# Image values as 1,040-byte rows without stored zeros, and probability units transposed in twos, in an early-fusion transformer block

### What does this kernel compute?

```python
h = tok(x, ln_gamma, ln_beta, W, b)              # (32, 16, 192)
h = concatenate([h, txt], axis=1)                # (32, 144, 192)
# attention, on n = layernorm(h)
Q, K, V = n @ W_Q, n @ W_K, n @ W_V              # per head
soft = softmax((Q @ K.T + causal_mask) / sqrt(64))
h = h + concat_heads(soft @ V) @ W_O
# experts, on n = layernorm(h); capacity 864 slots each
p, e = top_k(softmax(n @ Wr), 2); p = p / p.sum()
h = h + sum_over_kept(p * (gelu(n @ w1[e] + b1[e]) @ w2[e] + b2[e]))
```

### What was edited?

- `vimg_d` becomes (tokens, 3, 520): for each of the three heads of a group one stretch of 1,040 bytes, without zeros. The store of zeros in the prologue is gone, and so is its wait. `vi` is set to zero once, and each tile's load fills only the block of 32 partitions that belongs to a head, in three DMAs in place of two. The low and high parts of the image columns stand in another order for this (`pi`), and the product reads `vi` with a stride.
- Values are kept in the natural order of heads. So the weights of V come by one DMA for each block of rows in place of four.
- One transposing DMA handles two units (14 blocks), so there are four for a pair and two semaphores in place of four.
- The text rows of a pair are written to the output by one DMA in place of two (`stored` counts them).
- The hand-written orders of all engines are redone, for the step and for the last one.

```diff
-    vimg_d = nc.dram_tensor("vimg_d", (NI * IT * 3, 2 * H * (DH + 1)), F16, kind="Internal").ap()
+    vimg_d = nc.dram_tensor("vimg_d", (NI * IT, 3, 8 * (DH + 1)), F16, kind="Internal").ap()
...
-                            for n, w in ((0, wq), (1, wk)):
+                            for n, w in ((0, wq), (1, wk), (2, wv)):
...
-                            for g in range(4):
-                                h0 = head_of(3 * g)
-                                sp.dma_start(stage[p0:p0 + k, place, 2 * HD + g * D:2 * HD + (g + 1) * D]
-                                             .rearrange("p (r d) -> p r d", r=3),
-                                             wv[h0:h0 + 5:2, r:r + k, :].rearrange("h m d -> m h d")).then_inc(ld_w[lot], 16)
...
-                sp.wait_ge(c_zv, 1)
-                sp.dma_start(vimg_d.rearrange("(p a) n -> p a n", p=P), zv[:, :].unsqueeze(1).broadcast_to((P, NI * IT * 3 // P, 2 * H * (DH + 1)))).then_inc(zvd, 16)
                 hv = himg_d.rearrange("(p w) n -> p w n", w=4)
                 sp.wait_ge(e_him, 4)
                 sp.dma_start(hv, him[:, :, :]).then_inc(e_st, 16)
                 sp.wait_ge(e_st, 16)
-                sp.wait_ge(zvd, 16)
...
-        vi = sb("vi", [P, 2, 2, 4, 3, DH + 1], F16, att)
+        vi = sb("vi", [P, 2, 3, 2, 4, DH + 1], F16, att)
...
-        pi = pp[:, :, 6, :].rearrange("p n (t m) -> p n t m", t=2)[:, :, :, 0:3 * IT].rearrange("p n t (c r) -> p n t r c", r=3)
+        pi = pp[:, :, 6, 0:6 * IT].rearrange("p n (r t c) -> p n t r c", r=3, t=2)
...
-                wait(pe, f"ptt{u % NPB}", 16 * turns(p, u))
+                wait(pe, f"ptt{u // 2 % 2}", 16 * turns(p, u))
...
-                        pe.matmul(ops[:, z:z + 195], pt[:, u % NPB, 6, :],
-                                  vi[:, j, w, g, :, :].rearrange("p r d -> p (r d)"), start=w == 0, stop=False)
+                        pe.matmul(ops[:, z:z + 195].rearrange("p (r d) -> p r d", r=3), pt[:, u % NPB, 6, :],
+                                  vi[:, j, :, w, g, :], start=w == 0, stop=False)
...
                 wait(sp, "pvd", 8 * (p - 1) + 4 * j + 4)
-                r0 = 3 * (2 * (p - 2) + j) * IT
-                for t in range(2):
-                    sp.dma_start(vi[64 * t:64 * t + 48, j, :, :, :, :].rearrange("k z g r d -> k (z g r d)"),
-                                 vimg_d[r0:r0 + 3 * IT]).then_inc(S[f"vil{j}"], 16)
+                r0 = (2 * (p - 2) + j) * IT
+                for r in range(3):
+                    sp.dma_start(vi[32 * r:32 * r + 32, j, r, :, :, :].rearrange("p z g d -> p (z g d)"),
+                                 vimg_d[r0:r0 + IT, r, :].unsqueeze(0).broadcast_to((2, IT, 8 * (DH + 1)))).then_inc(S[f"vil{j}"], 16)
...
-                    rows_ = vimg_d[3 * r0:3 * (r0 + P)].rearrange("(p r) (g n) -> p r g n", r=3, g=8)
-                    val = v16[:, q, j, :, :, :].rearrange("p z (g r) d -> p (z g) r d", r=3)
+                    val = v16[:, q, j, :, :, :].rearrange("p z (f r g) d -> p r (z f) (g d)", f=2, r=3)
                     for r in range(3):
-                        sp.dma_start(rows_[:, r, :, r * (DH + 1):(r + 1) * (DH + 1)], val[:, :, r, :]).then_inc(S["vst"], 16)
-
-            def turn_p(off, u):
+                        sp.dma_start(vimg_d[r0:r0 + P, r, :].rearrange("p (a n) -> p a n", a=4), val[:, r, :, :]).then_inc(S["vst"], 16)
+
+            def turn_p(off, v):
...
-                n = 7 if isb(p) else 6
-                wait(sp, "pll", 8 * p + u + 1)
+                z = 2 * (v % 2)
+                wait(sp, "pll", 8 * p + 2 * v + 2)
                 if isb(p):
-                    wait(sp, "pli", 8 * (p - 2) + u + 1)
-                wait(sp, "pvd", 8 * p + u + 1 - NPB)
-                sp.dma_start(pt[:, u % NPB, 0:n, :], pp[:, u % NPB, 0:n, :].rearrange("p n c -> p (n c)"),
-                             transpose=True).then_inc(S[f"ptt{u % NPB}"], 16)
+                    wait(sp, "pli", 8 * (p - 2) + 2 * v + 2)
+                wait(sp, "pvd", 8 * p + 2 * v + 2 - NPB)
+                sp.dma_start(pt[:, z:z + 2, :, :].rearrange("p u n c -> p (u n) c"), pp[:, z:z + 2, :, :].rearrange("p u n c -> p (u n c)"),
+                             transpose=True).then_inc(S[f"ptt{v % 2}"], 16)
...
```

The order of SyncE's queue in a step, as one example of the lists that are redone:

```diff
-                turn_p(2, 5)
+                load_vi(2, 1)
+                turn_p(2, 2)
                 load_h(-1)
-                turn_p(2, 6)
-                turn_p(2, 7)
+                turn_p(2, 3)
                 load_vi(1, 0)
+                store_h(3)
                 load_res(2)
-                store_h(3)
                 store_v(1)
                 turn_p(1, 0)
+                turn_a(2, 0)
                 turn_p(1, 1)
-                turn_p(1, 2)
-                turn_a(2, 0)
-                turn_p(1, 3)
                 turn_a(2, 1)
-                load_vi(1, 1)
-                turn_p(1, 4)
```

More of the change, by code:

```diff
@@ L194, in build @@
         SPLITS = [(0, 0), (1, 1), (2, 0), (3, 1)]
-        LDW = [16 * 6, 16 * 12, 16 * 6, 16 * (12 + 4)]
+        LDW = [16 * 3, 16 * 6, 16 * 3, 16 * (12 + 4)]
         def split_hi(a, n, what, place):
@@ L587, in build @@
         selt = sb("selt", [P, 4, NE, 8], F32, att)
[L589 removed]
+        names = """hin_ld hres_ld stat rst xna xnh x16r xtp xte pjd pjh pjl sd mxd exd phd phi pli pll ptt0 ptt1 pvd
             rid ond ash asl att0 att1 wod h1d st2 l2r l2n l2h l2l x2p x2e rtd dld erd mhd cud cpd sld sldi dspi dsp outd vil0 vil1 vst
@@ L673, in live, with stored @@
             return 0 <= p < NPAIR
+        def stored(p):
+            return 16 * (p + min(p, NPAIR_A))
         def turns(p, u):
@@ L760, in pv @@
                 if g == 0 and isb(p):
-                    wait(pe, f"vil{j}", 16 * 2 * (p - 1))
+                    wait(pe, f"vil{j}", 16 * 3 * (p - 1))
                 z = u % 2 * 195
@@ L842, in step_pe @@
             if s < TAIL:
+                pv(2, 3)
+                item(1, 7)
+                scores(1, 1)
+                item(1, 8)
                 merge(3, 1)
+                pv(2, 4)
+                item(1, 9)
                 transpose_x(0)
-                item(1, 9)
-                pv(2, 4)
                 pv(2, 5)
+                scores(1, 2)
                 item(0, 0)
                 item(0, 1)
-                scores(1, 2)
-                count(4)
-                item(0, 2)
@@ L853, in step_pe @@
                 pv(2, 6)
                 pv(2, 7)
+                item(0, 2)
+                count(4)
+                scores(1, 3)
                 item(0, 3)
-                scores(1, 3)
+                item(0, 4)
                 transpose_r(3)
-                item(0, 4)
                 pv(1, 0)
+                pv(1, 1)
                 item(0, 5)
-                pv(1, 1)
+                router(3)
                 scores(0, 0)
-                router(3)
+                merge(2, 0)
@@ L864, in step_pe @@
                 item(0, 6)
                 pv(1, 2)
[L866 to L870, removed]
-            else:
[L872 to L878, removed]
+            else:
+                pv(2, 3); item(1, 7); merge(3, 1); scores(1, 1); item(1, 8); pv(2, 4); pv(2, 5); scores(1, 2)
+                count(4); item(1, 9); transpose_x(0); pv(2, 6); pv(2, 7); item(0, 0); item(0, 1); scores(1, 3)
+                item(0, 2); pv(1, 0); item(0, 3); pv(1, 1); item(0, 4); scores(0, 0); pv(1, 2); item(0, 5); pv(1, 3)
+                transpose_r(3); item(0, 6); item(0, 7); router(3); scores(0, 1); scores(0, 2); pv(1, 4); pv(1, 5)
+                merge(2, 0); merge(2, 1); scores(0, 3); pv(1, 6); pv(1, 7); count(3); transpose_r(2); item(0, 8)
+                pv(0, 0); router(2); pv(0, 1); merge(1, 0); item(0, 9); pv(0, 2); pv(0, 3); merge(1, 1); count(2)
+                pv(0, 4); pv(0, 5); pv(0, 6); pv(0, 7); transpose_r(1); router(1); merge(0, 0); merge(0, 1); count(1)
+                transpose_r(0); router(0); count(0)
@@ L974, in residual @@
                 wait(v, "hres_ld", 16 * (p + 1))
-                wait(v, "outd", 32 * p)
+                wait(v, "outd", stored(p))
                 v.scalar_tensor_tensor(h1[:, :, :], po[:, 0:2 * D].rearrange("p (j n) -> p j n", j=2), 1.0 / WS, hres[:, q, :, :],
@@ L1054, in chosen @@
                 ch.after(v, "mi")
+                ch.after(v, "sl")
                 ch.done(v.tensor_copy(ids(p)[1], mi[:, :, 0:2]), "ix")
@@ L1241, in step_dve @@
             if s < TAIL:
-                start_at(4)
-                place_img(6, 4)
                 top_at(4)
+                rowmax(1, 0)
+                rowmax(1, 1)
+                low(1, 6)
+                place_img(5, 0)
+                chosen(4)
+                keep_k(1)
+                low(1, 7)
+                one_hot(4)
                 inv(2, 1)
-                rowmax(1, 1)
-                chosen(4)
+                place_img(5, 1)
+                norm(2, 1)
+                rowmax(1, 2)
+                low(1, 8)
                 total(4)
```

(163 more changed lines are left out.)

65 lines of the change are left out of this document (12 added, 53 removed).

### What does the profiler show before the change?

The page is one execution under the profiler, slowest core; times in us unless marked ns, Lnnn a source line. Parts: engine busy times, 40 slices in busy tenths (PEclk is TensorE's granted clock), DMA queues, the critical chain, the costliest instruction groups (busy, mean ns, idle before and its releaser), DMA issues. The chain is left out here.

```text
span 787.8 us, 21880 instructions
## 1 busy us (share of the span) xinstructions
PE 645.3 (82%) x7947; PEld 519.0 (66%) x7947; DVE 566.7 (72%) x1612; ACT 552.8 (70%) x1347; POOL 509.9 (65%) x613
## 2 busy tenths in 40 slices
PE   2599166759999999999899998896309999999994
PEld 2599144548888777787677786775305767777774
DVE  6875125648899999999899998988554655556651
ACT  1876025759989888898788897885137776677760
POOL 8836222437777888888888888887560544444455
PEclk9899659889999999999999999999758999999998
DMA  9954849999999999999899999999306777665433
GB/s 285 235 157 93 306 138 48 156 116 166 176 189 166 198 188 175 184 178 186 189 189 159 193 177 177 174 192 160 73 15 153 157 155 153 133 105 127 65 35 35
DMA packets 296203, 121.23 MB, mean 154 GB/s; under 512 B 250046, under 2 KB 286635, under 8 KB 295840
## 3 DMA queue, kind: packets, MB, share of 16 engines
q1 hardware_dynamic: 284832, 109.10, 73.0%
q0 software_dynamic: 11264, 10.74, 8.5%
HBM read 40.68 MB, written 28.94 MB: 88 GB/s over the span
## 5 line engine op out<-in xcount | busy, mean ns | idle before, releaser
L1537 POOL TENSOR_TENSOR pp<-p,pp 128x384 f16<-128x384 f32 x144 | 132.4, 920 | 51.0 <-ACT pp L1387 49.9
L1886 POOL DMA_INDIRECT out<-y,tok x56 | 89.3, 1594 | 106.0 <-DVE y L1859 104.8
L700 PE MATMUL pj<-xt,wqkvh 128*128 128x256 f16 x648 | 110.7, 282 | 12.0 <-DVE qk L919 10.2
L1867 DVE TENSOR_TENSOR h<-g,h 128x432 f16<-128x432 f32 x96 | 58.3, 608 | 84.7 <-ACT h L1828 84.3
L919 DVE SCALAR_TENSOR_TENSOR qk<-pj,qk 128x512 f16<-128x512 f32 x108 | 73.1, 677 | 27.5 <-ACT qk L1352 27.1
L1387 ACT ACTIVATE pp<-p 128x384 f16<-128x384 f32 x144 | 79.4, 551 | 16.7 <-DMA pt<-pp 16.6
L700 PE MATMUL pj<-xt,wqkvl 128*128 128x256 f16 x432 | 85.5, 281 | 0.0
L1586 POOL DMA_INDIRECT xg_d<-rows,sli x64 | 66.1, 1032 | 29.1 <-DVE sli L1202 16.4
L1352 ACT ACTIVATE qk<-pj 128x512 f16<-128x512 f32 x108 | 66.5, 615 | 25.6 <-PE pj L700 24.5
L700 PEld LDWEIGHTS pj<-xt,wqkvh 128*128 128x128 f16 x648 | 58.8, 100 | 24.2 <-DVE qk L919 14.6
L1369 ACT ACTIVATE p<-ptp,nm 128x144 f32<-128x144 f32 (+1 forms) x216 | 67.6, 404 | 7.8 <-issue 6.4
(11 more groups left out here) (246 smaller groups left out, 2104.5 us busy)
## 6 DMA issues: line engine op xcount, KB each, us to landing
vi<-vimg_d SPq DMA_DIRECT2D x64, 146.2 KB
stage<-in_L_ffn_w SPq DMA_DIRECT2D x16, 384.0 KB, 5.5
xg_d<-zbuf SPq DMA_DIRECT2D x8, 588.0 KB, 5.8
vimg_d<-zv SPq DMA_DIRECT2D x1, 4680.0 KB, 14.7
stage<-in_L_ffn_w SPq DMA_DIRECT2D x8, 576.0 KB, 4.6
out<-h SPq DMA_DIRECT2D x36, 96.0 KB
stage<-in_L_ffn_w SPq DMA_DIRECT2D x16, 192.0 KB, 5.5
hin<-in_txt SPq DMA_DIRECT2D x16, 192.0 KB
```

The source lines that it names most:

```text
L700: mm = pe.matmul(bank[:, t * 256:(t + 1) * 256], (wqkvh, wqkvl)[w][:, b, c:c + P], xt[:, q, e, :], start=i == 0, stop=i == 4)
L1537: g.tensor_tensor(pl[:, u % NPB, :, :], p32[:, u % 2, :, IT:SEQ], ph[:, u % NPB, :, :], ALU.subtract).then_inc(S["pll"], 1)
L1867: v.tensor_tensor(h16[:, par, 1, m, c], g32[:, q % 2, :], h16[:, par, 0, m, c], ALU.subtract).then_inc(S["hld"], 1)
L1886: g.indirect_dma_start(out, bass.IndirectOffsetOnAxis(ap=tok[0:n, 1 - par, u, :], axis=0), y2[0:n, 1 - par, u, :], None, compute_op=ALU.ad ...
```

### How long did it take before?

| | |
|---|---|
| median of 3 runs | 795.43 us (795.09 to 797.96) |
| profiled execution, its own time | 789.73 us |
| its span | 787.8 us |
| busy: TensorE (PE) | 645.3 us, 82% |
| busy: VectorE (DVE) | 566.7 us, 72% |
| busy: ScalarE (ACT) | 552.8 us, 70% |
| busy: GpSimd (POOL) | 509.9 us, 65% |
| DMA | 121.23 MB, mean 154 GB/s |

### Faster or slower?

The edit saved 3.0% of the run time.

The kernel after takes 771.6 us (median of four runs, 770.79 to 774.76) beside 795.26 us of the kernel before (four runs): a ratio of 0.9704 with a 95% interval of 0.9668 to 0.974. In a second session on another chip it took 770.85 beside 792.03 us, 0.975 (0.9703 to 0.9797). The two profiled executions lie closer, 789.73 and 770.93 us, because the one of before was quicker than its timed runs; the traces therefore account for 18.8 us.

What follows compares the result with a forecast made beforehand. It took a DMA to bound the prologue's end, SyncE's queue the fill, and busy VectorE and TensorE the steady pipeline: 795.4 - 8.7 - 4 - 4 + 1, about 780 us, 8 times in 10 between 766 and 790.

Steps and rivals of the forecast that it cites:

- The prologue's end: Before the first attention load: without the store of zeros, the wait of 11.6 us falls to about 2.9, 8.7 us gone.
- The fill: While the pipeline fills: pieces of 260 bytes for 130 save 8.6 us of SyncE's queue time, 4 counted on the path.
- The steady pipeline: Steady stretch: fewer transposes and smaller `vi` loads relieve the DMA engines and close gaps, at most 9 us, 4 counted.
- VectorE is busy 97.41 of 100 us, so at most 2.6 us of gaps can close: Steady stretch: no VectorE work is taken out, so only 2.6 us of gaps in each 100 can close.
- The drain: Last pairs: a unit's transpose waits for its neighbour, which lengthens the drain; 1 us added.
- The way to the other side: Steady stretch: transposing in twos stalls 1.1 us in each of 16 steps, 18 us, ending at 801; slower by over 0.5%: 0.06.
- The experts: The experts' part of the kernel: forecast as untouched, with no term in the sum.

### Why the prediction held, and which of its terms did not

The main cause of the measured gain is the layout of the image values: put into the old kernel alone, without the joined transposes and the new orders, it took 773.52 us beside 791.19, 17.7 us less, where the whole change took 770.85 beside 792.03 in one session and 771.6 beside 795.26 in another. It acts in two places, both ahead of the steady pipeline. Below, the lead is how much earlier the kernel after reaches the same point of the work in its trace; a pair is two tiles of 128 rows, and the fill is the stretch in which the first pairs pass through.

- **The prologue's end: right.** The prediction took 8.7 us off, because the store of the image tokens stood behind 4,680 KB of zeros. That store now lands in 2.3 us where it took 11.2. From its issue to the first load of attention it is 3.28 us in place of 11.57, 8.3 us less (the prediction had 11.6 fall to 2.9), and the load starts 9.5 us sooner, since the store itself is issued 1.2 us sooner. With the zeros merely issued earlier in the old kernel, at 46.84 us ahead of a stretch in which the DMA engines are nearly idle, it took 782.77 us beside 791.04; with the zeros put back into the new one it took 781.07.
- **The fill: right mechanism, mis-sized.** Storing the image values holds SyncE's queue, with the transposes that TensorE waits for behind it; the prediction expected pieces of double length to save 8.6 us of queue time and counted 4 of these "on the path". The queue time fell by 9.2 us, as forecast. The step that failed was to count only half of it: the lead grew there by 11 us, from 9.5 to 20.5. Queue time is also not the measure, but the landing of the stores is. In the five kernels with one unit to a transpose, the first transpose behind the six stores of a pair lands 0.2 to 0.9 us after the last of these. With the new layout, but in pieces of 130 bytes and in the old orders, the stores held the queue only 2.1 us longer than before, while TensorE's two waits for the transposes grew from 16.0 to 23.7 us.

  From the first store's issue to the last landing it took 18.0 and 18.9 us before and 11.9 and 12.6 after, 12.4 us less. The joined transposes gave 3.6 of that back, because two units land 2.4 and 2.3 us behind the store. TensorE's two waits fell from 16.0 to 9.2 us. That the length of the pieces does it was shown by cutting the new stores into 130 bytes again: the waits rose to 25.6 us and the kernel took 789.68 us.

  Some 2 us more came outside of them: 1.4 ahead of the first store, where the kernels with the new orders take 25.4 to 26.4 us from the first load and those with the old ones 27.2 to 28.3, and 0.9 between the first product and the second store. TensorE's granted clock may have a part in the latter: over 122 to 150 us of the kernel before it was 0.82, between the chip's two levels of 1.2 and 2.4 GHz, and three products of 256 columns took 0.83 us behind the wait of 8.09 us, against 0.49 ahead of it; in the same stage after it was 0.92. Around the second store it did not differ (0.89 and 0.88).
- **The steady pipeline: not borne out.** The prediction counted 4 us from relieved DMA engines and fewer transposes. The lead grew by 2.9 us from the third pair to the 14th, but this is no larger than the spread between kernels: over these eleven pairs the kernel after took 254.5 us, and the one with the zeros put back, identical in this stretch, 258.4; the kernel before took 257.4. The DMA engines were relieved, from a share of 0.98 to 0.92 over the steady stretch, but with the layout alone the share was 0.94 and the eleven pairs took 258.7 us. The failed step was that a smaller load on the DMA engines would show as time: of the compute engines' waits in these pairs the profile puts none on a transfer before, and after at most 0.8 us for any engine. Going back to one transposing DMA for each unit took 772.31 us, so the number of transposes was no limit.
- **"VectorE is busy 97.41 of 100 us, so at most 2.6 us of gaps can close": a wrong bound.** VectorE's share fell to 94.24 without work taken out. The largest part is one subtraction of 128 x 16 values, 942 ns in the mean before and 163 ns after:

```profile
L1048 DVE TENSOR_TENSOR dl<-mx 128x16 f32<-128x16 f32 x18 | 17.0, 942 | 0.2 <-DVE mi L1040 0.2
```

```profile
L1041 DVE TENSOR_TENSOR dl<-mx 128x16 f32<-128x16 f32 x18 | 2.9, 163 | 0.0
```

Busy time there contains waiting inside instructions, and is no floor. The new orders moved this wait, not the layout: with the layout alone the subtraction took 970 ns. The time did not follow: over the eleven pairs kernels with the new orders took 254.5 to 259.7 us, those with the old ones 257.3 to 258.7.
- **The drain: right sign, mis-sized.** The prediction added 1 us. The lead falls from 23.4 to 16.9 us between the 14th and the last pair, and some 2 us come back while the last rows are sent, 4.4 us lost on balance. The kernels with the new orders take 110.5 to 112.2 us from the 14th pair's residual sum to the first transpose of the experts, with single or joined transposes; those with the old orders 107.9 to 109.0. So the new orders, not the joining, lengthen it.
- **The way to the other side did not come.** The prediction's strongest rival was that products wait for a second unit's values, 1.1 us in each step, and that the time ends at 801 us. It would show as a longer step; a pair took 23.1 us after and 23.4 before.

The experts were untouched, as forecast: from their first transpose on they took 199.1 us before and 199.3 after. The sum of 780 us lies 8 us above the 771.6 measured, and its range of 766 to 790 held the time; that it came this near is in part luck, since errors of both signs went into it. By the traces the gain is 9.5 + 11.0 + 2.9 - 4.4 = 19.0 us at the experts' first transpose, where the prediction had 8.7 + 4 + 4 - 1 = 15.7. The split between the two places of the layout is less firm: the zeros alone gave 8.3 us, and the remaining 9 or so of the 17.7 are put on the longer pieces by subtraction, as no run had them without the rest of the layout.

The Trainium skill, "DMA: Bandwidth & Descriptors", section "Specifications", asks for at least 512 bytes a transfer for line rate and says that shorter ones are read, modified and written. Both lengths here lie below that, so that the shorter was the slower (130 KB landed in 13.1 us in pieces of 130 bytes and in 7.2 us in pieces of 260) is what the traces add; whether that mechanism is the reason no run here shows.

### What carries over to other kernels?

Price a small-piece store by what stands behind it in its queue: look for the engine's wait on the next transfer, and let the pieces get longer before making transfers fewer. Look for stores that clear memory ahead of a stage's first load, and put them where the DMA share is near zero, or arrange the data so that nothing needs clearing. When a change has several parts, run the simplest one alone in the old order: here the layout alone reached 773.5 us against 771 of the whole, and most of the gain needed no new orders on any engine.

### What was not expected of the hardware?

- Short pieces landed later when they lay side by side. Six stores of 130 KB in pieces of 130 bytes whose starts are 390 bytes apart landed in 10.4 us in the median (10.7 with the zeros stored early); the same number in dense rows in 13.1 and 13.2. Why stays open.
- Some of VectorE's instructions stretched beside GpSimd's. In the kernel after, two normalisations of 128 x 192 took 4.09 us beside the clearing of `vi` (before, ahead of that clearing, 0.67):

```profile
88.93 2.97 POOL L1510 MEMSET vi<- 128x3120 f16 x1
88.94 4.09 DVE L960 TENSOR_SCALAR xn<-hin,mv,rstd 128x192 f32<-128x192 f32 x2 [0.89 <-POOL rstd L1548]
```

The Trainium skill, "SBUF — State Buffer", section "Who interferes with whom", has VectorE, in the modes that use two ports, and GpSimd share a pair of ports that whoever issues first holds for the whole instruction while the other is blocked. These rows agree with it in kind: the two normalisations end at 93.03 us, when GpSimd's run of clearings, this one and the shorter ones behind it, is over.

No cost of it shows here. The lead was down to 6.0 us at ScalarE's first copy of the transposed tokens (101.45 us before, 95.48 after), but the second load of image tokens, for which VectorE then sat idle for 6.1 us, was 10.5 us ahead (104.72 and 94.25), and the first store of image values 10.9.

The long subtractions of 128 x 16 values in the kernel before show the same thing. One of them runs from 286.72 to 288.35 us, and GpSimd's subtraction beside it ends at 288.31; the other long ones too end about 0.04 us after one of GpSimd's. In the kernel after they stand elsewhere in VectorE's order and take 0.16 us.
